# Row products of the attention maxima in 64-row tiles, two heads at a time

**Profiler page.** The page is one execution under the profiler, slowest core; times in us unless marked ns, Lnnn a source line. Parts: engine busy times, 40 slices in busy tenths (PEclk is TensorE's granted clock), DMA queues, the critical chain, the costliest instruction groups (busy, mean ns, idle before and its releaser), DMA issues.

```text
span 256.1 us, 4016 instructions
## 1 busy us (share of the span) xinstructions
PE 235.9 (92%) x1359; PEld 155.6 (61%) x1359; DVE 174.3 (68%) x515; ACT 115.4 (45%) x235; POOL 126.0 (49%) x171
## 2 busy tenths in 40 slices
PE   8679999999999999999879999999999999889981
PEld 3249876778788888787545555545555443337641
DVE  2895764477776777885959898899889970252043
ACT  2138844220221302000446756667566679773530
POOL 8169962947585576744652606635016440641000
PEclk9959999999999999999999999999999999999998
DMA  6913049978941202100069001970000000001102
GB/s 183 411 33 159 0 81 227 259 143 122 172 155 42 60 30 76 45 1 3 1 101 134 10 8 15 140 95 3 5 3 0 0 4 5 0 0 44 41 4 83
DMA packets 6982, 18.55 MB, mean 72 GB/s; under 512 B 1704, under 2 KB 2216, under 8 KB 6064
## 3 DMA queue, kind: packets, MB, share of 16 engines
q1 hardware_dynamic: 6368, 17.57, 30.2%
q10 hardware_dynamic: 592, 0.71, 0.9%
HBM read 10.77 MB, written 1.08 MB: 46 GB/s over the span
## 4 chain that ended last, share of the span: by engine, by line
PE 48%; DVE 20%; POOL 11%; ACT 8%; issue 6%; DMA 4%; SPq 2%; DVEq 0%; ACTq 0%
PE banks L1104 10%; PE banks L1037 10%; PE banks L1015 9%; PE banks L1087 7%; DVE banks L818 6%; ACT prob L618 5%; PE banks L1049 4%; DVE mx L813 4%; PE banks L1120 3%; DMA xs<-in_x 2%; POOL act_t L464 2%; PE banks L997 2%; SPq L319 2%; DMA cwb<-cw_scratch 2%; POOL gate_up_lo L447 1%
## 5 line engine op out<-in xcount | busy, mean ns | idle before, releaser
L618 ACT ACTIVATE prob<-banks 128x512 f32<-128x512 f32 (+2 forms) x160 | 77.0, 559 | 45.0 <-PE banks L1087 44.8
L1015 PE MATMUL banks<-k_stack,q_stack 128*128 128x512 f32 (+3 forms) x192 | 62.5, 358 | 2.4 <-DVE mx L813 0.8
L818 DVE CUSTOM_DVE_ANT_0 banks<-banks,mask_w 128x128 f32<-128x128 f32 (+3 forms) x128 | 59.5, 511 | 1.9 <-PE banks L1015 1.5
L1087 PE MATMUL banks<-q_stack,k_stack 128*128 128x512 f32 (+2 forms) x160 | 58.7, 404 | 0.2 <-DVE xs L864 0.2
L479 POOL TENSOR_SCALAR_AFFINE_SELECT prob<-prob 128x256 f32<-128x256 f32 x64 | 25.2, 407 | 53.1 <-ACT prob L618 52.4
L1087 PEld LDWEIGHTS banks<-q_stack,k_stack 128*128 128x128 f32 x160 | 28.7, 188 | 29.7 <-ACT prob L618 20.7
L1104 PE MATMUL banks<-prob,v_aug 128*32 128x512 f32 (+3 forms) x384 | 40.9, 497 | 4.8 <-issue 1.8
L813 DVE TENSOR_REDUCE mx<-banks 128x1 f32<-128x512 f32 x64 | 41.6, 683 | 5.5 <-PE banks L1015 5.3
L1015 PEld LDWEIGHTS banks<-k_stack,q_stack 128*128 128x128 f32 x192 | 34.4, 188 | 13.3 <-DVE mx L818 5.6
L469 POOL TENSOR_TENSOR act_lo<-act_t,act_hi 128x512 fp32r<-128x512 f32 x15 | 19.3, 1288 | 27.2 <-DVE act_hi L801 27.2
L600 ACT ACTIVATE act_t<-banks 128x512 f32<-128x512 f32 x16 | 9.6, 598 | 46.8 <-PE banks L1037 46.7
(11 more groups left out here) (152 smaller groups left out, 334.8 us busy)
## 6 DMA issues: line engine op xcount, KB each, us to landing
cwb<-cw_scratch SPq DMA_DIRECT2D x16, 256.0 KB, 4.0
eraw<-in_w_exp SPq DMA_DIRECT2D x4, 768.0 KB, 7.7
q_stack<-qT_hi SPq DMA_DIRECT2D x16, 128.0 KB, 4.5
k_stack<-kT_hi SPq DMA_DIRECT2D x16, 128.0 KB, 5.2
xs<-in_x SPq DMA_DIRECT2D x1, 1024.0 KB, 4.7
q_stack<-qT_lo SPq DMA_DIRECT2D x8, 128.0 KB, 5.1
k_stack<-kT_lo SPq DMA_DIRECT2D x8, 128.0 KB, 5.3
xs<-in_x SPq DMA_DIRECT2D x3, 256.0 KB, 5.0
```

Source lines behind the costliest of these rows:

```text
L618: nc.scalar.activation(prob[n % 3][:, heads[0]:heads[-1] + 1, 0:w], STB[s % 4][:, 0:len(heads) * w].rearrange("p (h q) -> p h q", h=len(he ...
L818: ins = nc.vector.tensor_tensor_reduce(src, src, mask_w[:, HALF - w:HALF], 1.0, MASKED, ALU.add, ALU.max, mx[g % 2][:, piece, slot(hh), qt ...
L1015: ins = nc.tensor.matmul(max_bank(g, i)[:, j * wc:(j + 1) * wc], qst[g % 3][:, slot(hh), qt * P:(qt + 1) * P], kst[g % 3][:, hh // 2, k0:k ...
L1087: nc.tensor.matmul(STB[s % 4][:, 0:len(heads) * w].rearrange("p (h q) -> p h q", h=len(heads)), kst[g % 3][:, heads[0] // 2, kt * P:(kt + ...
```

**Old kernel.**

| | before |
|---|---|
| median of three runs | 258.76 us |
| profiled execution, its span | 257.98 us, 256.1 us |
| TensorE, VectorE, ScalarE, GpSimd busy | 235.9, 174.3, 115.4, 126.0 us |
| row products (L1015): matmuls, busy | 192, 62.5 us |
| their maxima, no mask (L813) | 64 x 683 ns |
| their maxima, masked (L818), and its read | 128 x (511 + 139) ns |
| transposed scores (L1087): matmuls, busy | 160, 58.7 us |
| value products (L1104): matmuls, mean, busy | 384, 497 ns, 40.9 us |
| up product on VectorE (L794), one | 0.68 us |
| down products (L1049), from start to start | 0.12 us |

**Task.**

```python
xn = layernorm(x)                                  # (1, 1024, 256)
Qf = concat([ws * Q_std, where(use_ra, wr * K_low, ws * Q_low)])   # 16 heads, 16 wide
Kf = concat([ws * K_std, where(use_ra, wr * Q_low, ws * K_low)])
att = softmax(causal(Qf @ Kf.T / 4)) @ V           # per head
g, u = einsum('td,edf->tef', xn, gate_w), einsum('td,edf->tef', xn, up_w)
y = einsum('ted,te->td', einsum('tef,efd->ted', silu(g) * u, down_w), cw) * 4   # cw: top 2 of 8
out = x + att.reshape(T, C) @ W_proj.T + y
```

**Patch.** Two consecutive units of row products, of an even and an odd head each, are issued together. A matmul reads only its own head's 48 rows of both stacks, which places it in a 64-row half of the array. Units of two heads hold (0, 2) and (1, 3) in place of (0, 1) and (2, 3). TensorE waits for the banks of both units first, then alternates between them. In the mixture the pairs go into the three places of a step whole; in attention a pair follows every second score product. Scores, values and all that VectorE does per unit stay as they were.

```diff
--- before.py
+++ after.py
@@ -55,7 +55,7 @@
         for k0 in range(0, n, HALF):
             w = min(HALF, n - k0)
             if w <= HALF // 2:
-                out += [(qt, k0, w, w, k0 // HALF, (h, h + 1)) for h in range(0, GH, 2)]
+                out += [(qt, k0, w, w, k0 // HALF, (h, h + GH // 2)) for h in range(GH // 2)]
             else:
                 out += [(qt, k0, w, w, k0 // HALF, (h,)) for h in range(GH)]
     return out
@@ -79,6 +79,11 @@
 NATT = len(ATTU)
 MIXU = [(e, hf) for e in range(E) for hf in range(T // HALF)]
 HALF_ENDS = [max(i for i, u in enumerate(ATTU) if u[0] == hf) for hf in range(T // HALF)]
+
+
+def in_pairs(ranges):
+
+    return [range(2 * r.start, 2 * r.stop) for r in ranges]
 
 
 def spread(items, slots):
@@ -125,18 +130,19 @@
 
 
 def thirds(items):
-    items, n = list(items), len(items)
-    return [items[n * k // 3:n * (k + 1) // 3] for k in range(3)]
-
-
-MAX_COST = [64 + len(u[5]) * u[3] for u in MAXU]
+    items = list(items)
+    n = len(items) // 2
+    return [items[2 * (n * k // 3):2 * (n * (k + 1) // 3)] for k in range(3)]
+
+
+MAX_COST = [64 + len(u[5]) * u[3] for u in MAXU[::2]]
 
 
 MIX_FIRST = 3
 TAIL = 3
-MIX_MAX = [range(0)] * MIX_FIRST + spread(MAX_COST, [1] * (len(MIXU) - TAIL - MIX_FIRST))
+MIX_MAX = [range(0)] * MIX_FIRST + in_pairs(spread(MAX_COST, [1] * (len(MIXU) - TAIL - MIX_FIRST)))
 ATT_SLOTS = [u[3] + 128 for u in ATTU]
-ATT_MAX = spread(MAX_COST, ATT_SLOTS[-TAIL:] + ATT_SLOTS[:-TAIL])
+ATT_MAX = in_pairs(spread(MAX_COST, ATT_SLOTS[-TAIL:] + ATT_SLOTS[:-TAIL]))
 
 
 def slot_maxima(g, i):
@@ -1005,16 +1011,22 @@
 
             def row_scores(g, i):
 
-                qt, k0, wc, w, piece, heads = MAXU[i]
                 if i == 0:
                     pe.wait_ge(stack_in[g], 16 * STACK_DMAS)
-                before = MAX_BANK[g * NMAX + i][1]
-                if before >= 1:
-                    pe.wait_ge(max_used, before)
-                for j, hh in enumerate(heads):
-                    ins = nc.tensor.matmul(max_bank(g, i)[:, j * wc:(j + 1) * wc], qst[g % 3][:, slot(hh), qt * P:(qt + 1) * P],
-                                           kst[g % 3][:, hh // 2, k0:k0 + wc], start=True, stop=True)
-                ins.then_inc(max_mm, 1)
+                for j in (i, i + 1):
+                    before = MAX_BANK[g * NMAX + j][1]
+                    if before >= 1:
+                        pe.wait_ge(max_used, before)
+                qt, k0, wc, w, piece, first = MAXU[i]
+                for n in range(len(first)):
+                    for j in (i, i + 1):
+                        hh = MAXU[j][5][n]
+                        rows = slice(hh % 2 * HEADROWS, hh % 2 * HEADROWS + STK)
+                        ins = nc.tensor.matmul(max_bank(g, j)[:, n * wc:(n + 1) * wc],
+                                               qst[g % 3][rows, slot(hh), qt * P:(qt + 1) * P],
+                                               kst[g % 3][rows, hh // 2, k0:k0 + wc], start=True, stop=True)
+                        if n == len(first) - 1:
+                            ins.then_inc(max_mm, 1)
 
             def turn_max(g):
 
@@ -1061,16 +1073,16 @@
                 if f == 1:
                     pe.wait_ge(prep_lo, lows(len(PREP) - 1))
                     pe.wait_ge(prep_hi, len(PREP))
-                for gi in parts[0]:
+                for gi in parts[0][::2]:
                     row_scores(*gi)
                 gate_or_up(f, UPB, C, up_used, up_mm)
-                for gi in parts[1]:
+                for gi in parts[1][::2]:
                     row_scores(*gi)
                 if f >= 2:
                     down(f - 2)
                 if f == len(MIXU) - 1:
                     down(f - 1)
-                for gi in parts[2]:
+                for gi in parts[2][::2]:
                     row_scores(*gi)
             down(len(MIXU) - 1)
 
@@ -1127,13 +1139,13 @@
             for g in range(G):
                 pe.wait_ge(row_in[g], 16 * ROW_DMAS)
                 for i in range(NATT):
-                    todo = slot_maxima(g, i)
+                    todo = slot_maxima(g, i)[::2]
                     turning = i > 0 and turns(g, i - 1)
                     for e in range(len(ENTRY_HEADS[i])):
                         scores(g, i, e)
                         if turning and e == 1:
                             turn_max(g + 1)
-                        if todo and (e or not turning):
+                        if todo and e % 2:
                             row_scores(*todo.pop(0))
                     for gi in todo:
                         row_scores(*gi)
```

**After the run.** The kernel now needs 6.5% more time.

The kernel takes 276.25 us, median of four runs (274.39 to 286.09), against 258.74 us: 1.0647 times as long, 95% interval [1.0607, 1.0687], or 17.5 us more. A run more than 1.5% above the fastest of its kernel, at a lower mean granted clock, is left out of the ratios: here the longest, at 0.906 where the other three had 0.960.

What follows compares the result with a forecast made beforehand. The prediction took TensorE to set the pace where row products run. Terms of -15 (overlap), +24 (tiling changes) and +2 (bank wait) gave +11 us of TensorE, about half on the path: 264 us, range 252 to 274.

Steps and rivals of the forecast that it cites:

- Two products side by side save time on TensorE: Row products in mixture and attention: two side by side save about 0.24 us at 512 columns, estimated 15 us in all.
- Changing the tiling costs 0.3 us a pair, more than the pair saves: Around each of 80 pairs among full-array matmuls: two tiling changes and the tile's emptying, 0.3 us each, 24 us in all.
- About half of that lies on the path: Of +11 us on TensorE about half lengthens the kernel, since TensorE already waits for ScalarE in attention: 264 us.
- The wait for both banks costs 2 us, in the mixture alone: Mixture, two banks: a stall of some 0.2 us in ten steps, +2 us; attention only runs one unit less ahead.
- The strongest way named to the other side: Row tiles change without emptying the array; some 9 of the 15 us stay on the path, about 250 us; faster 0.27.

**Why the prediction was wrong.**

The forecast was slower, 264 us, with a range of 252 to 274. The direction held, though for other reasons in good part; the time, 276.25 us, lies above the range. The main cause of the 17.5 us is not one but two costs of about equal size: some 6.7 us for waiting until both banks of a pair are free, and 7.7 us for reading 48 rows instead of 128, of which 6.5 us are a stretch at half clock. About 3.4 us more come with the pairs' places. Three runs lead from one end to the other: pairs in their new places with all 128 rows and a wait for each bank by itself took 261.93 us; with the wait for both banks 268.59 us; with 48 rows as well, which is the change, 276.25 us. The other way round, 48 rows with a wait for each bank by itself took 270.56 us, so the wait cost 5.7 us there.

By stage, from the traces (first and last weight load of a row product, last down product of the mixture, end):

| us | before | 128 rows, each bank waited for by itself | 128 rows, wait for both banks | the change |
|---|---|---|---|---|
| to the first row product | 49.5 | 50.5 | 50.2 | 51.5 |
| from there to the last down product | 73.8 | 73.8 | 76.7 | 76.7 |
| from there to the last row product | 84.1 | 87.4 | 90.8 | 97.7 |
| rest | 48.7 | 48.8 | 48.8 | 48.8 |

The first line holds no row product and shows how far runs differ: the kernel with the gap ahead of the first value products filled, which is the change's up to there, took 50.0 us to the same point.

- **Two products side by side save time on TensorE: the overlap is real.** Two 512-column products run in 0.50 us, where one alone took 0.40 before, and the group's busy time fell from 62.5 to 40.0 us, of which 50.7 to 40.0 is the tiles' part (with 128 rows in the same places it is 50.7).
- **Changing the tiling costs 0.3 us a pair, more than the pair saves: right in sign, a little low.** A 512-column pair holds 0.64 us of the stream instead of 0.47, a loss of 0.17 where the forecast had 0.3 - 0.24 = 0.06. Over 80 pairs that would be some 14 us, an estimate, as many pairs are narrower.
- **About half of that lies on the path: this step failed.** In the change nothing of it shows at full clock (at most 0.4 us). In the mixture 48 and 128 rows, both with the wait for two banks, take 76.7 us each. In attention, from the sixth group of value products to the last row product, they take 225.9 - 153.0 = 72.9 and 217.7 - 145.2 = 72.5 us. TensorE spent those tenths where it waits for VectorE anyway. Without that wait the price does show: in the mixture at full clock, 48 rows cost 75.9 - 73.8 = 2.1 us in pairs that wait for each bank by itself, and 82.3 - 73.8 = 8.5 us one at a time in the kernel before. TensorE being 98% busy before the change was no proof that each of its tenths counted. In that trace the row product below starts 0.61 us after the matmul before it, where such a step takes 0.23; its weight load had waited 0.64 us for VectorE, and TensorE counts as idle for 0.22:

```profile
166.96 0.39 PE L1087 MATMUL banks<-q_stack,k_stack 128*128 128x512 f32 x1
...
167.57 0.19 PEld L1015 LDWEIGHTS banks<-k_stack,q_stack 128*128 128x128 f32 x1 [0.64 <-DVE mx L813]
167.57 0.44 PE L1015 MATMUL banks<-k_stack,q_stack 128*128 128x384 f32 x1 [0.22 <-DVE mx L813]
```

- **The wait for both banks costs 2 us, in the mixture alone: the mis-sized term.** With all 128 rows, it measured 6.7 us: 76.7 - 73.8 = 2.9 us in the mixture and 90.8 - 87.4 = 3.4 us in attention, where the forecast named it and gave it no price. VectorE waited 5.3 + 1.5 = 6.8 us for row products before the change, 5.3 + 5.6 = 10.9 us with a wait for each bank by itself, and 9.4 + 7.2 = 16.6 us with the wait for both. The Trainium skill, "TensorEngine Tiling (Array Packing)", PSUM Bottleneck, warns that tiling does not speed up emptying PSUM; the trace agrees: VectorE spends 683 ns on a bank as before, and the pair took away the bank that filled meanwhile.
- **TensorE's clock: missing from the forecast.** The change's granted clock was 0.50, the lower of its two levels, from about 133 to 150 us. From the first to the sixth group of value products the same work took 18.4 us, with 128 rows at full clock 11.9 us: 6.5 us. With 48 rows at full clock (the run with the gap filled) it took 12.05 us, so the clock and not the tiling is what makes it long. The clock fell while TensorE stood idle for 1.86 us ahead of the first value products; filling that gap only moved the fall to about 147 us and won no time clear of the spread (277.23 us). 48-row products one at a time, without pairs or a wait for two banks, kept the clock at 0.50 for over 100 us and took 344.76 us or more. With 128 rows and the change's waits the mean granted clock was 0.974 to 0.991 in four runs, against 0.960 or less. Why narrower rows keep the clock low stays open.
- **The new places of the pairs: given no price.** With a wait for each bank by itself and all 128 rows the kernel still took 261.93 against 258.57 us. In the traces the 3.3 us lie in attention. Part of it is a granted clock of 0.68 between 130 and 135 us; the rest, pairs behind every second score product instead of one behind each, was not run apart.

The strongest way named to the other side, that the tiling changes without emptying the array, did not come about: the trace shows 0.36 and 0.24 us in which the loads waited.

**What to carry to other kernels.**

Before issuing two units together, count the buffers: where two banks alternate between a producer and a consumer, waiting for both at once ends the overlap, even if the pair itself is faster. One bank more than the pair takes was not enough here: attention has three, and the wait for both cost 3.4 us there. A wait for each bank by itself, with the pairs where they were, won 6.7 us back with 128 rows and 5.7 us with 48. And a partial-array tile among full-array work should be judged by the granted clock of its stretch as well as by its matmul times: here the wait hid the tile's own price, and the half clock was not hidden.

**What was not expected of the hardware.**

The granted clock stayed low while TensorE counted as busy for 96% to 100% of the time: 0.50 over 16 us in the change, and 0.50 over 102 us with 48-row products one at a time. Both falls came at the idle stretch ahead of the first value products, 1.86 and 1.47 us long; with that stretch filled the change's clock fell all the same, later. In the same order and with the same waits, 128-row products kept 1.00 through attention in the profiled execution, across an idle stretch of 1.57 us. With 128 rows and a wait for each bank by itself the clock dipped behind that stretch, 2.04 us long there, but only briefly: 0.68 between 130 and 135 us, 0.98 over the next five, then 1.00. So narrower rows are not needed for a fall; what was shown is that with them the half clock lasts.
